# Windowed attention inside a four-layer kernel: the second query tile's scores as two block-diagonal blocks, one transposition per head and tile

## The chip, the cores and the metric

The kernel runs on all 8 cores of one Trainium2 chip. Each core computes two of the 16 sequences from beginning to end and exchanges nothing with the others. The metric is the device time of the slowest core in microseconds (us). Each core has five engines with their own instruction streams: TensorE (PE in the profile), VectorE (DVE), ScalarE (ACT), GpSimd (POOL) and SyncE (SP, which only starts DMA transfers here). They wait for one another by semaphores.

## The reference

Each sequence is 256 tokens of 256 channels. Four layers follow one another, and each ends with `x = layernorm(x + layer(x))`:

1. a selective state-space scan over the tokens (16 states for each channel);
2. a feed-forward network with ternary weights, `silu(x Wup) * (x Wgate)` and then `Wdown`;
3. attention with 16 heads of 16 channels in a sliding window, below;
4. a second feed-forward network, with full-precision weights.

```python
# C = WINDOW = 64, nc = 256 // 64 chunks of queries; each sees its own chunk of keys and the one before
kc = jnp.concatenate([kp[:, :, :-1], kp[:, :, 1:]], axis=-2)
diff = C + qa[:, None] - ka[None, :]
base = (diff >= 0) & (diff <= WINDOW)
scores = jnp.einsum('bhncd,bhnkd->bhnck', qc, kc) * SCALE
scores = jnp.where(mask[None, None], scores, -jnp.inf)
attn = jax.nn.softmax(scores, axis=-1)
out = jnp.einsum('bhnck,bhnkd->bhncd', attn, vc)
```

So a query looks at its own key and the 64 before it. A chunk of 64 queries needs 128 keys and no more.

## The kernel before, in words

A core's two sequences are numbered 0 and 1. The work is cut into pieces that are named by sequence, stage, kind and numbers: `P` is projections, `S` the scan, `A` the first feed-forward network, `B` attention, `C` the second network. `1.B.score.2.0` is sequence 1, attention, scores of unit 2, block 0. `ORDER_TEXT` (lines 45 to 138) is a table of the order in which every engine takes its pieces; after `@` stands the PSUM bank of a TensorE piece. Each engine walks through its list in order (`pieces`, line 435) and waits inside a piece for what it needs. Sequence 1 runs behind sequence 0, so that its `A` stage lies beside sequence 0's attention, and its attention beside the start of sequence 0's `C` stage.

Attention, for one sequence. `q`, `k`, `v` come from three-term products, because float32r operands are kept as a high and a low part (`hi`, `lo`). A unit `u` is four heads (64 channels), and there are four units.

- **k** (ACT L797, DVE L947): the high part of k goes to partitions 0 to 63 of `k_parts`, the low part to 64 to 127. **kx** (L537, six times on POOL, twice on DVE) multiplies it with a head mask into `Kx`, in which each of the four heads has its own 256 keys and zeros outside its channels.
- **q** (ACT L791, DVE L956): `q_hi` holds the high part twice, `q_lo` the low part over zeros.
- **score** (PE L1171 to L1173): block 0 is queries 0 to 127 by 128 keys for four heads (512 columns). Blocks 1 and 2 are queries 128 to 255 by the 192 keys from 64 on, for two heads each (384 columns). Each block is three matmuls: `q_lo`, `q_hi`, and the mask by an identity. DVE takes the maximum of each block (L975), ACT the exponential of each head (L812).
- **ptrans** (PE L1184): the probabilities are transposed, in three blocks of four 128x128 transpositions for each unit. ACT copies blocks 0 and 2 to SBUF (L822), DVE block 1 (L982).
- **pv** (PE L1209): two groups of eight heads. Each head takes 32 columns of the array, with 256 queries for the first tile of keys and 128 for the second. `rd` and `rden` bring the reciprocal sums into the same layout.
- **out_proj**, the residual and the norm, **turn** (transposition of x) and the `C` stage follow.

Other names that are needed: `down` is the projection that ends a feed-forward network; `norm`, `aggr`, `eps` and `apply` are the four steps of a layernorm on DVE, with the power by POOL (L687) between the last two; `high2` and `low2` split the three weights of the `C` stage (L444, L556).

## Time and profile before

| | |
|---|---|
| median of 3 runs | 187.45 us (186.99 to 188.5) |
| the profiled execution | 188.04 us; span of its slowest core, 4: 186.3 us |
| the other cores' spans | 183.8 to 186.2 us |
| busy, of the span | PE 149.2 (80%), DVE 144.3 (77%), ACT 124.8 (67%), POOL 96.9 (52%) |

The profile is of one execution, on its slowest core. The busy share is an average over stages that have different limits: up to some 85 us the scan keeps DVE, ACT and POOL full in turn, and from there on TensorE is the fullest. A stage is read by itself, by a table of windows, by the chain of work that ended last, and by the timelines of single engines. The difference between an execution's time and its span (1.7 us here) is start and end around it.

### The profile page before, as it was taken

To read this page: it belongs to the slowest core of one execution; us is meant where nothing else is said; L and a number is where in the kernel's file an instruction comes from. 1 tells how busy PE (TensorE), PEld (TensorE's weight loads), DVE (VectorE), ACT (ScalarE), POOL (GpSimd) and SP (SyncE) were. 2 spreads that over 40 slices of the span, in tenths; PEclk is the share of its full clock that TensorE was granted. 3 is DMA by queue.
4 is the path that set the end of the run, shared out by engine and by line. 5 is a ranking of instruction groups with operands and counts; after the bars stand their busy time and mean duration, and the time that the engine had idled before them with its cause. 6 is when DMAs were issued, how large, how long until landed. Compare 5 with 4: busy or idle time off the path is not lost.

```text
span 186.3 us, 3314 instructions; the slowest of 8 cores (183.8 to 186.3 us)
## 1 busy us (share of the span) xinstructions
PE 149.2 (80%) x1122; PEld 128.7 (69%) x1122; DVE 144.3 (77%) x278; ACT 124.8 (67%) x323; POOL 96.9 (52%) x71
## 2 busy tenths in 40 slices
PE   7855384274749942895999999999999999999990
PEld 2524283263649832884998796867879899999990
DVE  0188999879989999976489979596986767496853
ACT  2287989999986872405697988989897525445100
POOL 7303999985999994883786501127910033002021
PEclk9999879859969995798799999999999999999999
DMA  4599989571685996000000000000000000000011
GB/s 113 88 219 231 256 216 220 153 121 48 147 305 145 235 287 237 0 0 4 0 2 0 5 0 0 4 0 0 0 5 0 4 2 0 4 0 0 4 56 56
DMA packets 8672, 14.74 MB, mean 79 GB/s; under 512 B 784, under 2 KB 4560, under 8 KB 8656
## 3 DMA queue, kind: packets, MB, share of 16 engines
q1 hardware_dynamic: 8656, 14.54, 30.6%
q8 instruction: 9, 0.15, 0.3%
q14 instruction: 7, 0.06, 0.1%
HBM read 13.94 MB, written 0.59 MB: 78 GB/s over the span
## 4 chain that ended last, share of the span: by engine, by line
PE 56%; ACT 14%; DVE 13%; issue 7%; DMA 5%; POOL 3%; POOLq 0%; SPq 0%; DVEq 0%; ACTq 0%
PE ps L1035 27%; PE ps L1137 8%; ACT ps L741 6%; PE ps L1184 5%; DMA bs<-bc_rows 4%; PE ps L1209 3%; DVE hs L872 2%; PE ps L1065 2%; ACT w_raw L777 2%; PE ps L1171 2%; PE ps L1173 2%; PE ps L1172 2%; PE ps L1012 2%; PE ps L1104 2%; DVE x_tok L901 2%
## 5 line engine op out<-in xcount | busy, mean ns | idle before, releaser
L872 DVE TENSOR_TENSOR_SCAN hs<-ps,hs 128x512 f32<-128x512 f32 x24 | 28.4, 1210 | 1.8 <-ACT ps L741 1.7
L741 ACT ACTIVATE ps<-delta,A_neg 128x255 f32<-128x255 f32 x64 | 26.7, 462 | 4.5 <-DVE hs L872 4.3
L812 ACT ACTIVATE P<-ps,nb 128x128 f32<-128x128 f32 (+1 forms) x64 | 24.5, 412 | 2.0 <-DVE nb L975 1.4
L1065 PE MATMUL ps<-ident,hs 128*128 128x128 f32 x96 | 16.4, 330 | 9.0 <-POOL hs L494 9.0
L494 POOL TENSOR_TENSOR hs<-hs,cs 128x1024 f32<-128x1024 f32 x8 | 19.2, 2405 | 4.9 <-DVE hs L872 3.2
L1065 PEld LDWEIGHTS ps<-ident,hs 128*128 128x128 f32 x96 | 14.2, 174 | 9.7 <-POOL hs L494 9.7
L687 POOL TENSOR_TENSOR rstd<-var_eps,half_neg 128x2 f32<-128x2 f32 (+1 forms) x10 | 6.3, 635 | 24.1 <-DVE var_eps L895 23.8
L537 POOL TENSOR_TENSOR Kx<-k_parts,head 128x1024 fp32r<-128x1024 f32 x6 | 11.4, 1893 | 13.6 <-DVE k_parts L947 8.8
L1137 PE MATMUL ps<-w_down,h_lo 128*128 128x256 f32 x48 | 14.2, 315 | 4.6 <-DVE hid L930 4.1
L485 POOL TENSOR_TENSOR hs<-du,bs 128x1024 f32<-128x1024 f32 x4 | 9.5, 2368 | 12.5 <-DMA bs<-bc_rows 10.5
L923 DVE SCALAR_TENSOR_TENSOR th<-th,ps 128x256 f32<-128x256 f32 x32 | 13.1, 415 | 3.4 <-ACT gate L770 2.5
L768 ACT ACTIVATE th<-ps 128x256 f32<-128x256 f32 x16 | 6.2, 385 | 14.3 <-PE ps L1035 14.2
L975 DVE TENSOR_REDUCE nb<-ps 128x2 f32<-128x384 f32 (+1 forms) x24 | 13.8, 595 | 2.0 <-PE ps L1173 1.8
L812 ACT ACTIVATION_READ_ACCUMULATOR P<-ps,nb 128x1 f32 x64 | 14.3, 224 | 0.0
L1184 PE MATMUL ps<-ident,P 128*128 128x128 f32 x96 | 13.3, 275 | 0.2 <-DVE PT L982 0.2
L1137 PE MATMUL ps<-w_down,h_hi 128*128 128x256 f32 x48 | 13.4, 298 | 0.0
L1137 PEld LDWEIGHTS ps<-w_down,h_lo 128*128 128x128 f32 x48 | 9.9, 206 | 5.0 <-issue 4.2
L755 ACT ACTIVATE x_hi<-ps 128x512 fp32r<-128x512 f32 x6 | 3.6, 598 | 13.6 <-PE ps L1104 13.5
L1089 PE MATMUL ps<-ident,b_tok 128*128 128x128 f32 x40 | 7.2, 310 | 5.8 <-DVE hs L485 5.8
L1184 PEld LDWEIGHTS ps<-ident,P 128*128 128x128 f32 x96 | 11.0, 140 | 1.3 <-issue 0.6
L1035 PE MATMUL ps<-x_lo,w_up 128*128 128x256 f32 x32 | 9.3, 314 | 2.2 <-DVE hid L930 2.1
L485 DVE TENSOR_TENSOR hs<-du,ps 128x1024 f32<-128x1024 f32 x8 | 9.7, 1208 | 1.6 <-PE ps L1089 1.6
(177 smaller groups left out, 532.3 us busy)
## 6 DMA issues: line engine op xcount, KB each, us to landing
cs<-bc_rows SPq DMA_DIRECT2D x8, 256.0 KB, 7.0
gate<-bc_rows SPq DMA_DIRECT2D x8, 256.0 KB, 9.0
bs<-bc_rows SPq DMA_DIRECT2D x6, 256.0 KB, 6.8
w_raw<-wupT SPq DMA_DIRECT2D x1, 1024.0 KB, 8.3
w_raw<-wgateT SPq DMA_DIRECT2D x1, 1024.0 KB, 12.6
w_raw<-wdownT SPq DMA_DIRECT2D x1, 1024.0 KB, 11.2
w_gate<-wgT SPq DMA_DIRECT2D x1, 1024.0 KB, 9.4
w_up<-wuT SPq DMA_DIRECT2D x1, 1024.0 KB, 13.0
```

The source lines that it names most:

```text
L485: eng.tensor_tensor(hs_slots[g % STATES], du[j][:].unsqueeze(1).broadcast_to([P, 2, DH, T]), rows.unsqueeze(2).broadcast_to([P, 2, DH, T]) ...
L494: eng.tensor_tensor(hs_slots[g % STATES], hs_slots[g % STATES], cs[g % SLOTS_C][:].unsqueeze(2).broadcast_to([P, 2, DH, T]), ALU.mult).the ...
L537: eng.tensor_tensor(Kx[:, u % 2], k_parts[:, u].bitcast(F32).unsqueeze(1).broadcast_to([P, HU, T]), head[:].unsqueeze(2).broadcast_to([P, ...
L741: last = act.activation(dA[g % len(dA)][:, h, 1:], delta[j][:, h, 1:], ACT.Exp, scale=A_neg[:, h, i:i + 1])
L812: last = act.activation(dst, bank(j, "B", kind, u, b)[:, n * wid:(n + 1) * wid], ACT.Exp, bias=nb[:, u % 2, q, h:h + 1], accum_out=den[:, ...
L872: dve.tensor_tensor_scan(flat, dA[(j * NS + i) % len(dA)].rearrange("p h t -> p (h t)"), flat, 0.0, ALU.mult, ALU.add).then_inc(scn.sem, 1)
L923: dve.scalar_tensor_tensor(m, m, 1.0, pb[:, 0:T], ALU.add, ALU.mult).then_inc(mmd[f].sem, 1)
L975: dve.tensor_reduce(nb[:, u % 2, q, h0:h0 + n], bank(j, "B", kind, u, b)[:, :n * wid].rearrange("p (n w) -> p n w", n=n), AX.X, ALU.max, n ...
L1035: last = nc.tensor.matmul(dst, l, r, start=n == 0, stop=n == len(pairs) - 1)
L1065: last = nc.tensor.matmul(y[:, t * D + h * P:t * D + (h + 1) * P], hs_slots[(j * NP + n) % STATES][:, m, h, t * P:(t + 1) * P], ident[:], ...
L1137: last = nc.tensor.matmul(pb[:, 0:D], l, r, start=q == 0 and n == 0, stop=q == EK // 2 - 1 and n == len(terms) - 1)
L1184: last = nc.tensor.transpose(pb[:, n * P:(n + 1) * P], x, ident[:])
```

## The change

Keys and queries are cut so that no key outside the window is computed in the second query tile.

- Block 1 is now the whole second query tile: each half of 64 queries meets its own 128 keys (64 to 191 and 128 to 255), for four heads, in 512 columns. The two halves share one matmul: `q_second` is block-diagonal, the first half's channels and queries in the upper left 64x64 block, the second's in the lower right. As the partitions are used up by the halves, high and low parts take three matmuls. The mask takes one more for block 1, of 64 rows. In block 0 `q_lo` has 64 rows. A unit is 7 matmuls of 512 columns; it was 3 of 512 and 6 of 384.
- `k_parts` and `Kx` hold three sets of 128 keys (high over low for block 0, high and low for block 1): 1536 columns in place of 1024 for each `kx`.
- The probabilities are 128 wide for each head and tile: 8 transpositions a unit in place of 12, two copies in place of three. Each copy may stand on ACT or DVE (`copy`).
- The second query tile's pv has two halves of 64 queries. The first half needs v of tokens 64 to 191, a third tile of `Vz`, filled by two DMAs within SBUF (`vmid`, on SP).
- Copies of q and k are cut finer. The reciprocals become a piece of their own (`rden`).
- `ORDER_TEXT` is written anew for all engines, in all stages. All eight `kx` are on POOL; `high2.0` and `high2.1` go from ACT to DVE, `low2.2` from DVE to POOL.

```diff
-WIN = T - 64
+HALF = P // 2
...
+        0.A.down.0.0.2 0.A.down.0.0.3 0.A.down.0.1.0@4 0.A.down.0.1.1 0.A.down.0.1.2 0.A.down.0.1.3
+        1.S.sum.4 1.S.sum.5 1.S.sum.6 1.S.sum.7 0.B.turn.1@5 1.A.turn.0@3 0.B.k@6 0.B.q@2 1.A.ffn.0.0@5
+        1.A.ffn.0.1@4 0.B.v@3 1.A.ffn.0.2@7 1.A.ffn.0.3@1 1.A.ffn.0.4@2 0.B.score.0.0@0 0.B.score.0.1@3
...
-        mask1 = sb("mask1", [P, WIN], BF16)
-        mask0 = mask1[:, WIN - P:]
+        mask = sb("mask", [P, P + HALF], BF16)
+        mask_own = mask[:, HALF:HALF + P]
+        mask_band = mask[HALF:P, HALF:HALF + P]
+        eye_twice = sb("eye_twice", [P, P], BF16)
-        q_hi = sb("q_hi", [P, UNITS, T], F32R)
-        q_lo = sb("q_lo", [P, UNITS, T], F32R)
-        k_parts = sb("k_parts", [P, UNITS, T], F32R)
-        Kx = sb("Kx", [P, 2, HU, T], F32R)
-        Vz = sb("Vz", [P, TT, H, 2 * HC])
+        q_hi = sb("q_hi", [P, UNITS, P], F32R)
+        q_lo = sb("q_lo", [HALF, UNITS, P], F32R)
+        q_second = sb("q_second", [P, 2, UNITS, P], F32R)
+        k_parts = sb("k_parts", [P, UNITS, 3, P], F32R)
+        Kx = sb("Kx", [P, 2, HU, 3, P], F32R)
+        Vz = sb("Vz", [P, TT + 1, H, 2 * HC])
...
-                sc.wait(eng, *((j, 3 * (u - 1)) if u >= 2 else (j - 1, 3 * (UNITS - 1 + u))))
-                eng.tensor_tensor(Kx[:, u % 2], k_parts[:, u].bitcast(F32).unsqueeze(1).broadcast_to([P, HU, T]),
-                                  head[:].unsqueeze(2).broadcast_to([P, HU, T]), ALU.mult).then_inc(kx.sem, 1)
+                sc.wait(eng, *((j, 2 * (u - 1)) if u >= 2 else (j - 1, 2 * (UNITS - 1 + u))))
+                eng.tensor_tensor(Kx[:, u % 2].rearrange("p h a k -> p h (a k)"),
+                                  k_parts[:, u].rearrange("p a k -> p (a k)").bitcast(F32).unsqueeze(1)
+                                  .broadcast_to([P, HU, 3 * P]),
+                                  head[:].unsqueeze(2).broadcast_to([P, HU, 3 * P]), ALU.mult).then_inc(kx.sem, 1)
+            elif kind == "ptrans" and which != "pe":
+
+                u, b = at
+                tt.wait(eng, j, 2 * u + b + 1)
+                if j or u:
+                    ptc[b].wait(eng, j, u)
+                pv.wait(eng, *((j, 1) if u >= 2 else (j - 1, DH)))
+                copy(which, eng, (PT0, PT1)[b][:, u % 2].rearrange("p a b -> p (a b)"), bank(j, "B", kind, u, b)[:]
+                     ).then_inc(ptc[b].sem, 1)
...
+                elif kind == "vmid":
+
+                    vz.wait(sp_, j, 2)
+                    sp_.dma_start(Vz[0:HALF, TT], Vz[HALF:P, 0]).then_inc(vmid.sem, 16)
+                    sp_.dma_start(Vz[HALF:P, TT], Vz[0:HALF, 1]).then_inc(vmid.sem, 16)
...
+                    sc.wait(act, j - 1, 2 * UNITS)
+                    for odd in range(2):
+                        src = bank(j, "B", kind)[64 * odd:64 * odd + 64, :].rearrange("p (g t) -> p g t", g=DH)
+                        for rows in (slice(0, HALF), slice(HALF, P)):
+                            act.activation(q_hi[rows, odd::2], src[:, :, 0:P], ACT.Copy, scale=SCALE)
+                        for c in range(2):
+                            own = slice(c * HALF, (c + 1) * HALF)
+                            last = act.activation(q_second[own, 0, odd::2, own],
+                                                  src[:, :, P + c * HALF:P + (c + 1) * HALF], ACT.Copy, scale=SCALE)
                     last.then_inc(qh.sem, 1)
                 elif kind == "k":
                     km.wait(act, j, 1)
                     kx.wait(act, j - 1, UNITS)
-                    for half in range(2):
-                        last = act.activation(k_parts[0:64, half::2, :], bank(j, "B", kind)[64 * half:64 * half + 64, :]
-                                              .rearrange("p (g t) -> p g t", g=DH), ACT.Copy)
+                    for odd in range(2):
+                        src = bank(j, "B", kind)[64 * odd:64 * odd + 64, :].rearrange("p (g t) -> p g t", g=DH)
+                        act.activation(k_parts[0:HALF, odd::2, 0], src[:, :, 0:P], ACT.Copy)
+                        for c in range(2):
+                            last = act.activation(k_parts[c * HALF:(c + 1) * HALF, odd::2, 1],
+                                                  src[:, :, (c + 1) * HALF:(c + 1) * HALF + P], ACT.Copy)
...
-                    for half in range(2):
-                        last = dve.tensor_tensor(k_parts[64:P, half::2, :],
-                                                 bank(j, "B", kind)[64 * half:64 * half + 64, :]
-                                                 .rearrange("p (g t) -> p g t", g=DH),
-                                                 k_parts[0:64, half::2, :].bitcast(F32), ALU.subtract)
+                    for odd in range(2):
+                        src = bank(j, "B", kind)[64 * odd:64 * odd + 64, :].rearrange("p (g t) -> p g t", g=DH)
+                        dve.tensor_tensor(k_parts[HALF:P, odd::2, 0], src[:, :, 0:P],
+                                          k_parts[0:HALF, odd::2, 0].bitcast(F32), ALU.subtract)
+                        for c in range(2):
+                            rows = slice(c * HALF, (c + 1) * HALF)
+                            last = dve.tensor_tensor(k_parts[rows, odd::2, 2],
+                                                     src[:, :, (c + 1) * HALF:(c + 1) * HALF + P],
+                                                     k_parts[rows, odd::2, 1].bitcast(F32), ALU.subtract)
...
                     pb = take(j, "B", kind, u, b)
+                    keys = [Kx[:, u % 2, :, a] for a in range(3)]
+                    flat = pb[:].rearrange("p (n w) -> p n w", n=HU)
                     if b == 0:
-                        q0, k_, m_, n, wid = 0, Kx[:, u % 2, :, 0:P], mask0, HU, P
+                        nc.tensor.matmul(flat, q_hi[:, u], keys[0], start=True, stop=False)
                     else:
-                        q0, k_, m_, n, wid = P, Kx[:, u % 2, 2 * b - 2:2 * b, T - WIN:T], mask1, 2, WIN
-                    dst = pb[:, :n * wid].rearrange("p (n w) -> p n w", n=n)
-                    nc.tensor.matmul(dst, q_lo[:, u, q0:q0 + P], k_, start=True, stop=False)
-                    nc.tensor.matmul(dst, q_hi[:, u, q0:q0 + P], k_, start=False, stop=False)
-                    nc.tensor.matmul(dst, ident_b[:], m_[:].unsqueeze(1).broadcast_to([P, n, wid]),
-                                     start=False, stop=True).then_inc(sc.sem, 1)
+                        first = bank(j, "B", kind, u, 0)[:].rearrange("p (n w) -> p n w", n=HU)
+                        nc.tensor.matmul(first, q_lo[:, u], keys[0][0:HALF], start=False, stop=False)
+                        nc.tensor.matmul(flat, eye_twice[HALF:P], mask_band.unsqueeze(1).broadcast_to([HALF, HU, P]),
+                                         start=True, stop=False)
+                        nc.tensor.matmul(first, ident_b[:], mask_own.unsqueeze(1).broadcast_to([P, HU, P]),
+                                         start=False, stop=True).then_inc(sc.sem, 1)
+                        for n, (q, k_) in enumerate(((1, 1), (0, 2), (0, 1))):
+                            last = nc.tensor.matmul(flat, q_second[:, q, u], keys[k_], start=False, stop=n == 2)
+                        last.then_inc(sc.sem, 1)
                 elif kind == "ptrans":
                     u, b = at
-                    ex.wait(pe, j, 3 * u + min(b + 2, 3))
+                    ex.wait(pe, j, 2 * u + b + 1)
                     pb = take(j, "B", kind, u, b)
-                    if b < 2:
-                        src = [x for h in (2 * b, 2 * b + 1) for x in (P0[:, u % 2, h], P1[:, u % 2, h, 0:P])]
-                    else:
-                        src = [P1[:, u % 2, h, P:T] for h in range(HU)]
-                    for n, x in enumerate(src):
-                        last = nc.tensor.transpose(pb[:, n * P:(n + 1) * P], x, ident[:])
+                    for h in range(HU):
+                        last = nc.tensor.transpose(pb[:, h * P:(h + 1) * P], (P0, P1)[b][:, u % 2, h], ident[:])
                     last.then_inc(tt.sem, 1)
                 elif kind == "rd":
 
@@ -1195,20 +1213,21 @@
                 elif kind == "pv":
 
                     g = at[0]
-                    ptd.wait(pe, j, 2 * g + 2)
-                    pta.wait(pe, j, 4 * g + 4)
+                    for copied in ptc:
+                        copied.wait(pe, j, 2 * g + 2)
                     if g == 0:
-                        vz.wait(pe, j, 2)
+                        vmid.wait(pe, j, 32)
                     pb = take(j, "B", kind, g)
+                    tiles = ((0, slice(0, P), PT0, slice(0, P)), (TT, slice(P, P + HALF), PT1, slice(0, HALF)),
+                             (1, slice(P + HALF, T), PT1, slice(HALF, P)))
                     for n in range(2):
-                        for t in range(TT):
+                        for i, (t, cols, probs, qs) in enumerate(tiles):
                             for pr in range(HG // 2):
                                 h = 2 * pr + n
                                 u, m = h // HU, h % HU
-                                cols, probs = (slice(0, T), PT0) if t == 0 else (slice(P, T), PT1)
                                 last = nc.tensor.matmul(pb[32 * pr:32 * pr + 32, cols], Vz[:, t, g * HG + h],
-                                                        probs[:, u, m], start=n == 0 and t == 0,
-                                                        stop=n == 1 and t == 1)
+                                                        probs[:, u, m, qs], start=n == 0 and i == 0,
+                                                        stop=n == 1 and i == 2)
```

How the table moves the work, at three places. TensorE, end of the scan: the transposition of sequence 0's x, that of sequence 1's x (L1104, L1121 in the new file) and the first matmuls of `0.B.k`. Before, the first of the two transpositions stands alone, and the other follows behind the 12 matmuls of k:

```order
L1065 MATMUL ps<-ident,hs 128x128 x16
L1065 MATMUL ps<-ident,th 128x128 x8
L1104 MATMUL ps<-ident,x_tok 128x128 x4
L1035 MATMUL ps<-x_hi,w_qkv_lo 128x256
L1035 MATMUL ps<-x_lo,w_qkv_hi 128x256
```

```order
L1082 MATMUL ps<-ident,hs 128x128 x24
L1082 MATMUL ps<-ident,th 128x128 x8
L1121 MATMUL ps<-ident,x_tok 128x128 x8
L1052 MATMUL ps<-x_hi,w_qkv_lo 128x256
L1052 MATMUL ps<-x_lo,w_qkv_hi 128x256
```

Now both transpositions stand ahead of k.

TensorE, between the end of `1.A.down` (L1137, L1154 in the new file) and the start of `1.B.k` (L1035, L1052), the last rows of each; before:

```order
L1137 MATMUL ps<-w_down,h_hi 128x256
L1171 MATMUL ps<-Kx,q_lo 128x384
L1172 MATMUL ps<-Kx,q_hi 128x384
L1173 MATMUL ps<-mask,ident_b 128x384
L1184 MATMUL ps<-ident,P 128x128 x4
...
L1104 MATMUL ps<-ident,x_tok 128x128 x4
L1184 MATMUL ps<-ident,P 128x128 x4
L1171 MATMUL ps<-Kx,q_lo 128x384
L1172 MATMUL ps<-Kx,q_hi 128x384
L1173 MATMUL ps<-mask,ident_b 128x384
L1184 MATMUL ps<-ident,P 128x128 x4
L1035 MATMUL ps<-x_hi,w_qkv_lo 128x256
```

```order
L1154 MATMUL ps<-w_down,h_hi 128x256
L1202 MATMUL ps<-ident,P 128x128 x4
L1186 MATMUL ps<-Kx,q_hi 128x512
L1202 MATMUL ps<-ident,P 128x128 x4
L1189 MATMUL ps<-Kx,q_lo 128x512
L1190 MATMUL ps<-mask,eye_twice 128x512
L1192 MATMUL ps<-mask,ident_b 128x512
L1195 MATMUL ps<-Kx,q_second 128x512 x3
L1121 MATMUL ps<-ident,x_tok 128x128 x4
L1202 MATMUL ps<-ident,P 128x128 x4
L1052 MATMUL ps<-x_hi,w_qkv_lo 128x256
```

Before, four score blocks and two groups of four transpositions stand between `down` and the transposition of x, and one block with two groups between that and k. Now it is one unit of scores with two groups, and then a single group.

POOL, from `low2.0` (L556, L565 in the new file) to the power of sequence 0's attention norm (L687, L704); before and now:

```order
L556 TENSOR_TENSOR w_gate_lo<-w_gate,w_gate_hi 128x2048
L537 TENSOR_TENSOR Kx<-k_parts,head 128x1024 x2
L526 TENSOR_TENSOR h_lo<-hid,h_hi 128x512 x2
L537 TENSOR_TENSOR Kx<-k_parts,head 128x1024
L526 TENSOR_TENSOR h_lo<-hid,h_hi 128x512
L687 TENSOR_TENSOR rstd<-var_eps,half_neg 128x2
L537 TENSOR_TENSOR Kx<-k_parts,head 128x1024 x2
L556 TENSOR_TENSOR w_up_lo<-w_up,w_up_hi 128x2048
L537 TENSOR_TENSOR Kx<-k_parts,head 128x1024
L687 TENSOR_TENSOR rstd<-var_eps,half_neg 128x2
```

```order
L565 TENSOR_TENSOR w_gate_lo<-w_gate,w_gate_hi 128x2048
L535 TENSOR_TENSOR Kx<-k_parts,head 128x1536 x2
L524 TENSOR_TENSOR h_lo<-hid,h_hi 128x512
L535 TENSOR_TENSOR Kx<-k_parts,head 128x1536
L524 TENSOR_TENSOR h_lo<-hid,h_hi 128x512
L535 TENSOR_TENSOR Kx<-k_parts,head 128x1536
L704 TENSOR_TENSOR rstd<-var_eps,half_neg 128x2
L565 TENSOR_TENSOR w_up_lo<-w_up,w_up_hi 128x2048
L535 TENSOR_TENSOR Kx<-k_parts,head 128x1536 x4
L704 TENSOR_TENSOR rstd<-var_eps,half_neg 128x2
```

`w_up_lo` now stands ahead of the first `kx` of sequence 1, and all four of them follow in a row.

## Rows read from the trace of the kernel before

**Rows 1.** Page, TensorE's busy tenths in 40 slices of the span.
```profile
PE   7855384274749942895999999999999999999990
```

**Rows 2.** Windows: stretch, us, busy us of each engine (instructions), granted clock, DMA.
```profile
80.00:90.00 10.00, 7.48 (x51) 6.80 (x51) 6.05 (x20) 2.40 (x2) 6.42 (x5) 0.85 0.01 2
...
120.00:130.00 10.00, 9.83 (x108) 7.27 (x100) 7.45 (x14) 9.35 (x38) 5.13 (x3) 1.00 0.00 0
```

**Rows 3.** Chain that ended last, 86 to 90 us: start, length, work.
```profile
86.71 2.62 PE ps L1035 x12
89.34 0.85 PE ps L1104 x4
```

**Rows 4.** The same chain, TensorE's pieces of attention.
```profile
98.01 0.23 PE ps L1171
...
99.65 0.18 PE ps L1171
...
107.36 0.44 PE ps L1184 x4
...
119.43 1.48 PE ps L1209 x32
...
124.75 0.22 PE ps L1192 x2
...
134.26 1.76 PE ps L1035 x8
```

**Rows 5.** The same chain across sequence 1's norm, and at the end.
```profile
107.80 2.39 PE ps L1137 x20
...
115.86 3.14 PE ps L1035 x24
...
143.08 3.08 PE ps L1035 x24
...
178.95 0.43 DVE x_tok L937
```

**Rows 6.** Timeline, VectorE and TensorE: start, length, operation, idle time before.
```profile
86.38 0.99 DVE L901 TENSOR_SCALAR x_tok<-ps,mv,rstd 128x256 f32<-128x256 f32 x2
118.83 1.39 DVE L947 TENSOR_TENSOR k_parts<-ps,k_parts 64x512 fp32r<-64x512 f32 x2 [1.47 <-ACT k_parts L797]
119.36 1.24 PEld L1209 LDWEIGHTS ps<-PT,Vz 128*32 128x32 f32 x32 [0.17 <-issue]
120.80 0.20 PEld L1184 LDWEIGHTS ps<-ident,P 128*128 128x128 f32 x2 [0.20 <-issue]
123.28 0.48 PE L1171 MATMUL ps<-Kx,q_lo 128*128 128x512 f32 x1
```

**Rows 7.** Timeline, ScalarE and POOL, sequence 1's k and first Kx.
```profile
117.59 1.20 ACT L797 ACTIVATE k_parts<-ps 64x512 fp32r<-64x512 f32 x2
120.30 1.89 POOL L537 TENSOR_TENSOR Kx<-k_parts,head 128x1024 fp32r<-128x1024 f32 x1 [7.55 <-DVE k_parts L947]
125.06 0.37 ACT L812 ACTIVATE P<-ps,nb 128x128 f32<-128x128 f32 x1 [0.46 <-DVE nb L975]
...
125.42 0.36 ACT L812 ACTIVATE P<-ps,nb 128x128 f32<-128x128 f32 x1
128.61 4.58 POOL L556 TENSOR_TENSOR w_up_lo<-w_up,w_up_hi 128x2048 fp32r<-128x2048 f32 x1
140.29 0.42 ACT L812 ACTIVATE P<-ps,nb 128x192 f32<-128x192 f32 x1
```

**Rows 8.** Chain that ended last, its store of B and C rows.
```profile
6.42 1.70 DMA bc_rows<-o_ch
```

**Rows 9.** Groups by form, 86 to 150 us: busy us, mean ns, idle before.
```profile
L998 DVE TENSOR_TENSOR o_ch<-ps,rd_ch 128x256 f32<-128x256 f32 x4 | 1.7, 418 | 0.0
L828 ACT ACTIVATE rd_ch<-ps 128x256 f32<-128x256 f32 x4 | 1.6, 403 | 0.0
L444 DVE CAST w_down<-w_down 128x2048 fp32r<-128x2048 f32 x1 | 1.2, 1220 | 0.0
```

264 lines of the change are left out of this document (121 added, 143 removed).

## Prediction

> **What bounds the kernel now.** The page comes first, in its 40 slices [rows 1]: from the 20th slice on PE reads 9, and only the last slice is empty. The windows say the same in numbers and show what else is full [rows 2]: between 120 and 130 us PE is busy for 9.8 of 10 us at full granted clock, ACT for 9.35, DVE for 7.45. Then the chain of waits. From the first `k` of attention (86.71 us [rows 3]) to the last `down` (178.95 [rows 5]) it is nearly all TensorE. It leaves it in one place: sequence 1's norm between 110.19 us, where the 20 matmuls from 107.80 end, and 115.86, where `1.B.k` starts [rows 5]. Those 5.67 us are a chain through DVE, POOL and ACT, and other TensorE work lies beside them. So time on TensorE counts in full outside that stretch. In it nothing counts that is taken from TensorE; it only leaves a hole.
>
> **Prices on TensorE, from start to start in the chain** [rows 4]. A matmul of 512 columns is 0.23 us, of 384 columns 0.18, a group of four transpositions 0.44, a group of pv 1.48, the transposition of the reciprocals 0.22, the eight float32 matmuls of 256 columns 1.76, or 0.22 each.
>
> *Scores.* A unit was 3 x 0.23 + 6 x 0.18 = 1.77 us. Now it is seven of 512 columns. Two of them use 64 of the 128 rows each (`q_lo` the lower rows, the band mask the upper ones) and write different banks. No row shows two such matmuls together. The nearest is pv, where four heads each take a quarter of the columns: its 16 matmuls are 32 passes, which one after the other would be 16 x 0.22 + 16 x 0.11 = 5.3 us, and take 1.48. So parts of the array do run beside each other, and I take the pair as one slot. Going over to part of the array and back has a price as well: the weight loads stand idle for 0.17 us ahead of pv and for 0.20 behind it [rows 6], about 0.06 more than the usual distance of transpositions (0.11). Six slots and two changes: 6 x 0.23 + 0.12 = 1.50, or 0.27 saved a unit. The ends are 1.38 (changes free) and 7 x 0.23 + 2 x 0.20 = 2.01 (no pair, changes dear).
>
> *Transpositions.* Three groups a unit become two, 0.44 saved a unit, the surest term.
>
> *pv.* In 1.48 us each quarter does four passes of 256 columns and four of 128: 4 x 0.22 + 4 x 0.11 = 1.32, which leaves 0.16, or 0.02 for each pass. Now it is 4 x 0.11 + 8 x 0.055 + 12 x 0.02 = 1.12, 0.36 saved. The ends are 0.99 (by columns alone) and 2.2 (48 passes at today's 1.48 / 32 = 0.046). I take 1.12, as the columns explain nine tenths of today's time. The Trainium skill (TensorEngine Tiling (Array Packing), Instruction Overhead and Key Properties) speaks against this cut: each matmul has about 60 cycles of overhead, so that a dimension that is already small should not be cut, and a change of tiling mode drains the array. [...]
>
> **The sum, along TensorE's time.**
>
> 1. *Up to the end of `1.A.down`.* Both transpositions of x now stand ahead of `0.B.k`, and the second waits for DVE's apply of sequence 1, which ends at 86.38 + 0.99 = 87.37 [rows 6]. Before, k (2.62) and then the transposition (0.85) ended at 90.19 [rows 3]; now they end at 87.37 + 0.85 + 2.62 = 90.84, **+0.65**. Those 12 matmuls take 0.22 each against 0.12 later, as the granted clock is at its lower level, 1.2 GHz, for a part of that window (0.85 on the mean [rows 2]); at full clock throughout the term would be -0.9. Scores of three blocks of 512 and four of 384 (9 x 0.23 + 12 x 0.18 = 4.2) become three units (4.5), **+0.3**. Three groups of transpositions become one, **-0.9**. Together 0.
> 2. *The norm of sequence 1.* 5.67 us as before, **0**. Ahead of x's transposition TensorE has 2 x 0.44 + 1.50 = 2.4 us of other work in place of 3.1, and behind it 0.44 in place of some 1.4: over 1.5 us of the saving are idle time here. ACT would have to be late for more. A score block is 4 x 0.36 = 1.4 us on ACT (125.06 to 125.42 [rows 7]); behind the copy of `0.B.ptrans.0.1`, which TensorE makes by 110.6, stand two of them ahead of x_hi, so ACT is there at 114, when x's transposition is ready.
> 3. *From `1.B.k` (115.86) to the first matmul of the last stage (143.08)* [rows 5]. 17 groups of transpositions become 12, **-2.2**; four units of scores, **-1.1**; three pv, **-1.1**; `1.B.rd.1` now stands ahead, **+0.2**. And a new wait. From the end of k on TensorE (12 of 24 matmuls of 3.14 us, 117.43) to the first `Kx` (120.30 + 1.89 = 122.19) it was 4.8 us [rows 7]. ACT's two copies (1.20) become six of half the size: 0.40 by its row of 256 columns [rows 9], in which neighbours overlap, 0.33 taken, 2.0 in all. DVE's two (1.39 [rows 6]) become six, 0.42 by the row [rows 9], 0.35 taken, 2.1. POOL's `kx` has 1536 columns, 1.5 x 1.89 = 2.84. That is 0.8 + 0.7 + 0.95 more: the first `Kx` is there at 124.6 us. TensorE is there at 119.0 + 1.12 (pv) + 4 x 0.44 + 0.22 + 1.42 (v, 12 matmuls) = 123.5; before, it began these scores at 123.28 [rows 6]. **+1.1**. Together -3.1.
> 4. *The last stage.* One pv and one `rd` less in it, **-0.6**; its own 36 us of TensorE are untouched.
>
> The sum is 0 + 0 - 3.1 - 0.6 = **-3.7 us**: 188.04 becomes 184.3 for the profiled execution. It stood 0.6 above the median, so the median goes from 187.45 to **183.8**.
>
> **What is costed at nothing, and its cover.** `w_up_lo` (4.58 [rows 7]) stands ahead of sequence 1's `kx` on POOL; its high part is made on DVE (1.22 [rows 9]) right behind x_lo at 115.8, so it ends near 121.7, when `k_parts` is ready (121.5): if either is later, it shows at once, one for one. The three other `kx` follow at 2.84 each, the last ends near 133, and TensorE asks for it near 133. `low2.2` on POOL is needed only by the last stage's `down`, many us behind its first matmul. `vmid`: two small DMAs; the nearest row is a small store of 1.70 us [rows 8]. On SP they stand behind loads that have ended long before (DMA share 0.00 to 0.01 [rows 2]), nothing but the output stores is behind them, and v is copied about 7 us ahead of its first pv. ACT's exponentials of sequence 1 begin near 125.9, and eight blocks of 1.4, a copy and `rd` make 137.7; before, the last began at 140.29 [rows 7]. The last stage would start at 140: 2 us of slack. DVE has fewer maxima and copies, and pays for it with the two casts.
>
> **Rivals.**
>
> - *The holes fill.* With less waiting on `Kx` and with TensorE at full clock at the first k (-1.1 and -1.5 against the sum), pv by columns (-0.5): -6.8, or 180.7; half of it gives **182**. For it: every engine has less to do. Against it: the norm's 5.67 us are latency, and the order has little to put there.
> - *The attention becomes a chain of small steps.* The copies of k cost 0.40 and 0.42 each in place of 0.33 and 0.35 (+0.8), `w_up_lo` comes late (+0.5), and the last stage's x_lo stands behind `rden.1` on DVE, so that it waits for the last exponential, and the 2 us of slack are gone (+1.4): -1.0, or **186.5**. For it: ACT's 9.35 of 10 us [rows 2]. Against it: ACT's own work shrinks by some 2 us.
> - *Part of the array is dear*, the side of slower. One mechanism: matmuls on a part of the rows or columns are paid by the instruction, and each change empties the array. A unit of scores is 2.01 in place of 1.50 (seven units, as the eighth lies in the norm's hole: 3.6 more), pv 2.2 in place of 1.12 (four, 4.3 more): -3.7 + 7.9 = +4.2, **191.7**; with the pv alone +0.6. It decides from 5.6 us of extra price on, the gain and 1.9 more, some 70% of these ends. For it: the idle weight loads [rows 6]. Against it: pv's 1.32 of 1.48 us.
> - *The pair does not run as a pair*: a unit is 7 x 0.23 + 0.12 = 1.73, hardly anything is saved on scores, 7 x 0.23 = 1.6 of the sum is gone, 185.4. It lies in the forecast's own bounds.
>
> **Chances and range.** A measurement of this kernel tells about 1% (1.9 us) from no change: faster is below 185.6, slower above 189.3. The forecast (182.8 to 185.6) has 0.42, the filled holes 0.18, the chain of small steps, 185.6 to 189.3, 0.27 with what part of the dear array falls there, the dear array beyond it 0.13. So faster 0.60, same 0.27, slower 0.13. The range goes from 181.0 (0.05 below) to 189.5 (0.12 above).
>
> **What would show it.** (a) The groups of transpositions: 64 in place of 96 at 0.44 for four. (b) A unit of scores in the chain: 1.5, against 1.73 or 2.0; `q_lo` and the band mask should start nearly together. (c) pv in the chain: 1.1, against 2.2. (d) `1.B.k` within half a us of 115.9, with more idle PE ahead of it. (e) The first scores of sequence 1 released by `Kx`, near 124.6. (f) The last stage's first matmul near 140, and from there 36 us as before. A scan stage that ends other than at 86 us would come from the rewritten order, which I cost at nothing outside these places, and would make the sum wrong without a step of it failing.

## The result, and the profile after

| | before | after |
|---|---|---|
| median | 187.38 us (4 runs) | **195.71 us** (193.85 to 196.25, 4 runs) |
| ratio | | **1.0421** [1.0347, 1.0494]: slower |
| profiled execution | 188.04 us, span 186.3 | 193.85 us, span 192.1 |

The ratio and its interval are worked out over the fast runs, those in which no die ran at a lower clock, and not as the quotient of the two medians (1.044).

183.8 us was predicted, with a range up to 189.5. The page of the changed kernel, TensorE's and POOL's tenths, its clock, the DMA share, and three groups of instructions (busy us, mean ns, idle time before them):

```profile
PE   7929747463859954793998998889799999999990
POOL 6405429999699998594649882469741374036031
PEclk9985576888589997599699999799999999999998
DMA  4381796864924569800001100000200000000002
...
L492 POOL TENSOR_TENSOR hs<-hs,cs 128x1024 f32<-128x1024 f32 x8 | 19.3, 2407 | 11.0 <-DMA cs<-bc_rows 6.0
L535 POOL TENSOR_TENSOR Kx<-k_parts,head 128x1536 fp32r<-128x1536 f32 x8 | 22.0, 2747 | 5.9 <-DVE k_parts L966 4.2
...
L834 ACT ACTIVATE P<-ps,nb 128x128 f32<-128x128 f32 x64 | 22.5, 383 | 2.6 <-DVE nb L996 2.4
```

Where [rows 1] had a row of nines from the 20th slice on, there are now eights in the 22nd and from the 25th to the 27th, and a seven in the 29th. And POOL waited 6.0 us for a transfer in the scan. Three cuts of the span tell where the time went; each is the start of a group of matmuls (`0.B.k`, `1.B.k`, the last stage's first), read on all eight cores. The table has median and, in brackets, lowest and highest of the cores; 2.1 us of the span follow behind its last column.

| us | first k at | first k to `1.B.k` | `1.B.k` to the last stage | last stage to VectorE's last step |
|---|---|---|---|---|
| before | 86.3 (85.3 to 86.8) | 28.2 (27.6 to 29.15) | 27.2 (27.20 to 27.25) | 41.1 |
| after | **93.2** (91.5 to 93.9) | 28.0 (28.0 to 29.65) | 27.6 (27.55 to **28.4**) | 40.2 |

So 6.9 us were lost ahead of the first matmul of attention, in the scan, which the prediction had costed at nothing. And attention, which should have given 3.7, gave nothing. The chain of waits of after shows the first loss (start, length, work):

```profile
15.29 1.86 PE ps L1052 x4
...
17.18 0.38 ACT o_ch L728
...
17.58 0.32 SPq L632
...
18.40 8.92 DMA cs<-bc_rows
...
27.45 2.35 POOL hs L492
```

L632 is the store of sequence 1's B and C rows, `1.P.rows`. It waits for ScalarE's copy (L728), and in the new order of SyncE's queue the loads of `0.S.B.5`, `0.S.C.1` and `0.S.C.2` stand behind it. POOL's second product with rows of C (`cs`) needs one of them, at 27.45 us. In the kernel before the chain has sequence 0's store in this place [rows 8], and a load for POOL behind it. Sequence 1's store is issued at 11.41 there, 6.2 us earlier:

```profile
8.52 8.27 DMA bs<-bc_rows
```

```profile
11.41 0.32 SPq L623 DMA_DIRECT2D bc_rows<-o_ch  x1
```

The waits by engine, of after again, say the same as its chain (total us, times, longest):

```profile
SPq L632 <- ACT o_ch L728: 11.3, 2, 7.6
...
POOL hs L492 <- DMA cs<-bc_rows: 6.0, 1, 6.0
```

ScalarE is late with the copy because TensorE now makes these rows (`1.P.bcproj`, 15.29 us) behind the second `spread`; the copy starts 0.03 us behind the end of these matmuls. ScalarE's own order has `0.S.dA.0`, `dA.1` and `1.P.xproj` ahead of the copy as well, but the chain shows no wait for them.

### The profile page after: what moved, and what is told of

Its sections match the earlier page's. It is cut to its first block, busy times and chain, and to the rows that moved or that the text cites. A ratio compares the mean times of both kernels' runs of the same rounds, so it can differ in the third digit from the quotient of the medians.

```text
span 192.1 us, 3367 instructions; the slowest of 8 cores (191.0 to 192.1 us)
## 1 busy us (share of the span) xinstructions
PE 151.6 (79%) x1138; PEld 130.5 (68%) x1138; DVE 145.4 (76%) x279; ACT 119.9 (62%) x333; POOL 115.2 (60%) x78
## 4 chain that ended last, share of the span: by engine, by line
PE 45%; DVE 17%; ACT 15%; issue 11%; POOL 5%; DMA 5%; SPq 0%; POOLq 0%; DVEq 0%
PE ps L1052 24%; PE ps L1154 6%; DMA cs<-bc_rows 5%; ACT ps L758 4%; DVE hs L886 3%; PE ps L1195 2%; PE ps L1202 2%; PE ps L1121 2%; PE ps L1029 2%; DVE x_tok L915 2%; PE ps L1192 1%; DVE x_lo L923 1%; DVE th L886 1%; ACT q_hi L808 1%; PE ps L1189 1%
## 5 line engine op out<-in xcount | busy, mean ns | idle before, releaser
L535 POOL TENSOR_TENSOR Kx<-k_parts,head 128x1536 fp32r<-128x1536 f32 x8 | 22.0, 2747 | 5.9 <-DVE k_parts L966 4.2
L834 ACT ACTIVATE P<-ps,nb 128x128 f32<-128x128 f32 x64 | 22.5, 383 | 2.6 <-DVE nb L996 2.4
L1082 PE MATMUL ps<-ident,hs 128*128 128x128 f32 x96 | 15.1, 314 | 5.2 <-POOL hs L492 5.2
L704 POOL TENSOR_TENSOR rstd<-var_eps,half_neg 128x2 f32<-128x2 f32 (+1 forms) x10 | 6.3, 635 | 20.0 <-DVE var_eps L909 19.8
L1082 PEld LDWEIGHTS ps<-ident,hs 128*128 128x128 f32 x96 | 13.3, 166 | 6.0 <-POOL hs L492 6.0
L1154 PE MATMUL ps<-w_down,h_lo 128*128 128x256 f32 x48 | 13.7, 305 | 1.8 <-DVE hid L944 1.8
L1154 PE MATMUL ps<-w_down,h_hi 128*128 128x256 f32 x48 | 13.3, 298 | 0.0
L1052 PE MATMUL ps<-x_lo,w_up 128*128 128x256 f32 x32 | 9.4, 313 | 4.9 <-DVE hid L944 4.6
L1106 PE MATMUL ps<-ident,b_tok 128*128 128x128 f32 x40 | 8.9, 366 | 5.0 <-DVE hs L483 2.7
L996 DVE TENSOR_REDUCE nb<-ps 128x4 f32<-128x512 f32 x16 | 10.7, 685 | 1.6 <-PE ps L1192 1.4
L575 POOL TENSOR_TENSOR h<-th,gate 128x512 f32<-128x512 f32 x4 | 5.3, 1330 | 10.6 <-DVE th L937 10.5
L1154 PEld LDWEIGHTS ps<-w_down,h_lo 128*128 128x128 f32 x48 | 10.0, 209 | 2.1 <-issue 2.0
L1106 PEld LDWEIGHTS ps<-ident,b_tok 128*128 128x128 f32 x40 | 6.6, 192 | 6.1 <-issue 4.8
L1052 PEld LDWEIGHTS ps<-x_lo,w_up 128*128 128x128 f32 x32 | 6.3, 196 | 6.0 <-DVE hid L944 5.3
```

The lines of the kernel that those rows point to most:

```text
L535: eng.tensor_tensor(Kx[:, u % 2].rearrange("p h a k -> p h (a k)"), k_parts[:, u].rearrange("p a k -> p (a k)").bitcast(F32).unsqueeze(1) ...
L834: last = act.activation((P0, P1)[b][:, u % 2, h], bank(j, "B", kind, u, b)[:, h * P:(h + 1) * P], ACT.Exp, bias=nb[:, u % 2, b, h:h + 1], ...
L996: dve.tensor_reduce(nb[:, u % 2, b], bank(j, "B", kind, u, b)[:].rearrange("p (n w) -> p n w", n=HU), AX.X, ALU.max, negate=True).then_inc ...
L1052: last = nc.tensor.matmul(dst, l, r, start=n == 0, stop=n == len(pairs) - 1)
L1082: last = nc.tensor.matmul(y[:, t * D + h * P:t * D + (h + 1) * P], hs_slots[(j * NP + n) % STATES][:, m, h, t * P:(t + 1) * P], ident[:], ...
L1106: last = nc.tensor.transpose(ps[BANK_B][:, m * T + t * P:m * T + (t + 1) * P], row, ident[:])
```

## Experiments on the scan

All ratios are to the kernel before, measured beside it. "Old" and "new" name the orders of before and of the change.

**The two halves of the change apart.** The order's tables are cut where attention begins: once the changed kernel with the old scan order, once the kernel before with the new one.

> The changed kernel's attention and last stage, with the order of before on every engine for the projections, the scan and sequence 0's first network (TensorE and ScalarE up to 0.B.turn.1, VectorE up to 1.A.eps.0, SyncE up to the last weight; POOL's is the same anyway). 1.A.turn.0 still stands ahead of 0.B.k. Theory A (the loss is in the rewritten order of the scan stage): the first k starts near 88.4 us instead of 92.8, since the apply of sequence 1 ends at 87.4 as before and the transposition follows; 4.3 us less than the changed kernel, about 191.4. Theory B (the loss is in the attention's own steps, and the scan's lateness only takes up slack): within 1.5 us of the changed kernel, 194 to 196.

> The kernel before, with the changed kernel's order for the projections, the scan and sequence 0's first network alone. Theory A: the scan ends some 3.6 to 4.2 us later (x_lo of sequence 0 at 90.6 instead of 86.4), all of it on the path: 191 to 191.6. Theory B: 187.4 to 188.5, the delay is made up behind it.

Measured: **1.0116** [1.0072, 1.0159] and **1.0339** [1.0295, 1.0383]. The old attention with the new scan is 6.2 us slower, with no matmul of it changed: the most of the loss has nothing to do with blocks of 64 queries. The theory on the scan's order has it, though its size was set too low.

**One piece of SyncE's queue in the changed kernel.**

```
-0.S.C.0 1.P.rows 0.S.B.5 0.S.C.1 0.S.C.2
+0.S.C.0 0.S.C.1 0.S.C.2 1.P.rows 0.S.B.5
```

> The changed kernel with one move on SyncE: the store of sequence 1's B and C rows (1.P.rows, which waits for ScalarE's copy until 17.2 us, before 11.0) stands behind the loads 0.S.C.1 and 0.S.C.2, no longer ahead of them. Theory A with its narrow cause (a queue in order, with a late piece at its head, holds back the loads of C; POOL waited 6.0 us for the one that landed at 27.3): POOL's second product starts near 22 us instead of 27.4, and 3 to 4 us come back, 191.5 to 192.7. Theory A without that cause (the order of ScalarE and TensorE in the scan is what costs): under 1 us comes back. Theory B: no difference.

Measured 192.04 us, **1.0243** [1.0196, 1.0289]: 3.7 us of it. POOL's second product with `cs` starts at 22.57 us in place of 27.45, and the first k comes at 88.8 us (median) in place of 93.2.

**All of the new scan order but SyncE's**, in the kernel before.

> The kernel before with the changed kernel's scan order of TensorE, ScalarE and VectorE, but with its own order of SyncE's queue (with all of them it was 1.0339). Theory Q (the queue does it: the store of 1.P.rows stands ahead of loads of B and C that POOL's products wait for): the ratio is 1.000 to 1.010. Theory E (the other engines' order costs on its own: 1.P.bcproj behind the second spread makes 1.P.rows late wherever it stands): 1.012 to 1.03, and the first k of attention comes 2 to 5 us later than with the old order.

**1.0157** [1.0128, 1.0186], first k at 87.7. So the queue's order is half of it, and the rest is in the other engines. Here other loads stand behind the late store, and the chain runs through one of them:

```profile
15.61 0.38 ACT o_ch L712
16.01 0.32 SPq L624
...
17.82 12.63 DMA gate<-bc_rows
...
30.47 1.80 POOL hs L486
```

**The late rows alone, and everything but them** (both in the kernel before, SyncE's order old). The edit of the second, in TensorE's table; ScalarE's copies go along. The first has the upper line's order, and all else old.

```
-1.P.xproj 0.S.spread.0 0.S.spread.1 1.P.bcproj 1.P.dtproj
+1.P.xproj 1.P.bcproj 0.S.spread.0 0.S.spread.1 1.P.dtproj
```

> The kernel before with one piece of the new scan order: sequence 1's B and C rows are made later (TensorE's 1.P.bcproj behind the second spread, ScalarE's copies of 1.P.xproj and 1.P.bcproj behind dA.1), so that their store is issued near 16 us in place of 11.4; SyncE's order as before. With the whole new order of TensorE, ScalarE and VectorE the kernel was at 1.0157. Theory R (this one delay does it, since loads of B and C for POOL stand behind the store in SyncE's queue): 1.010 to 1.018. Theory O (the many small moves of products, dbu and dA do it): 0.998 to 1.006.

> The complement: the kernel before with the new scan order of TensorE, ScalarE and VectorE except that those rows are made early, as before (SyncE's order as before); with them late it was at 1.0157. Theory R: 0.998 to 1.006, and the first k of attention comes 1.4 us or more earlier than there (median of the cores 87.7, before 86.3). Theory O: 1.010 to 1.018.

The first gave no ratio: its four runs lie between 189.64 and 199.95 us. Its profiled one, at 189.64, has the first k at 87.6 (up to 89.8), which fits the late store but is one execution. The complement is clear: **0.9961** [0.993, 0.9991], first k at **84.9**. With the rows early the new scan order of the three engines is no loss but brings the first k 1.4 us earlier than the old one on the median core (0.7 us by the ratio). Their small moves, taken together, were a gain, and one of them cost more than all the rest brought.

**The same in the changed kernel**, attention untouched, and SyncE's queue in the order of before.

> The changed kernel itself (1.0421), with one piece undone: sequence 1's rows are made early (1.P.bcproj right behind 1.P.xproj on TensorE, both copies ahead of dA.0 on ScalarE) and SyncE's queue has the order of before. Everything else, attention and its order too, is the change. Theory R (the late store of these rows is the whole loss of the scan): the first k of attention comes at 85 to 87 us in place of 93, and the ratio falls to 1.002 to 1.012, what the blocks of attention lose by themselves. Theory O (other moves of the scan order count too): 1.015 to 1.025.

188.88 us, **1.0063** [1.0029, 1.0097], first k at 86.1. Its chain runs through sequence 0's load again, as before, and POOL's second product with `cs` starts at 21.82 in place of 27.45; the chain of this run, then POOL's timeline in it and in the changed kernel:

```profile
8.24 8.57 DMA bs<-bc_rows
```

```profile
21.82 2.35 POOL L491 TENSOR_TENSOR hs<-hs,cs 128x1024 f32<-128x1024 f32 x1 [0.17 <-POOL hs L491]
```

```profile
27.45 2.35 POOL L492 TENSOR_TENSOR hs<-hs,cs 128x1024 f32<-128x1024 f32 x1 [5.99 <-DMA cs<-bc_rows]
```

The scan's loss is settled: the late store, and where it stands in the queue. How SyncE's new order does with the rows early was not run. What is left is a loss of 0.6%, with the scan's small gain in it; with the old scan order it was 1.2%. That loss is attention's.

## Experiments on attention

**TensorE was relieved, and stood idle instead.** Windows over `1.B.k` to the last stage, before (core 4) and after (core 0): us, then busy us and count of PE, PEld, DVE, ACT, POOL, granted clock, DMA.

```profile
115.86:143.08 27.22, 27.05 (x255) 21.52 (x255) 20.64 (x45) 24.74 (x98) 10.87 (x5) 1.00 0.01 2
```

```profile
121.61:149.21 27.60, 24.11 (x276) 19.12 (x277) 21.73 (x46) 23.56 (x105) 16.26 (x6) 1.00 0.05 11
```

Busy time fell by 2.94 us, and 3.49 us are idle where 0.17 were. The timeline of that core names the six places (start, length, operation, idle time before it and who ended it); they sum to 3.48:

```profile
128.21 0.63 PE L1202 MATMUL ps<-ident,P 128*128 128x128 f32 x4 [1.20 <-DVE k_parts L966]
129.09 0.39 PE L1052 MATMUL ps<-w_qkv_lo,x_hi 128*128 128x256 f32 x1 [0.25 <-ACT PT L442]
130.93 0.63 PE L1202 MATMUL ps<-ident,P 128*128 128x128 f32 x4 [0.16 <-DVE q_second L978]
136.25 0.50 PE L1189 MATMUL ps<-Kx,q_lo 64*128 64x512 f32 x1 [1.32 <-ACT P L834]
145.46 1.09 PE L1228 MATMUL ps<-PT,Vz 128*32 128x128 f32 x48 [0.39 <-issue]
149.21 0.35 PE L1052 MATMUL ps<-x_hi,w_gate_lo 128*128 128x256 f32 x1 [0.16 <-DVE x_lo L923]
```

The slowest core, 3, has the second loss of this stretch: 28.3 us in place of 27.6, as k and q took it 4.55 us, not 3.07.

**The second transposition of x behind `0.B.k`**, on the changed kernel with the old scan order. This version (1.0085, below "the base") carries the next four.

> The same, and 0.B.k stands ahead of 1.A.turn.0 on TensorE, as before. Theory A: the first k starts at 86.7 us, 1.7 us ahead of the run with the transposition in front; 189.7 to 190.5. What then remains over 187.4 is the attention's own loss. Theory B: no difference to the run with the transposition in front, above 194.

188.92 us, **1.0085** [1.0049, 1.012], beside 1.0116 with it ahead: 0.3 us by the medians, less than the 0.65 of the sum, and within the intervals.

**A slow copy on VectorE.** In the changed kernel's profile, VectorE and POOL at the start of sequence 1's scores:

```profile
120.12 0.29 DVE L1007 COPY rden_x<-rden 128x256 f32<-128x256 f32 x1
...
128.74 8.51 POOL L535 TENSOR_TENSOR Kx<-k_parts,head 128x1536 fp32r<-128x1536 f32 x3 [1.55 <-DVE k_parts L966]
...
131.76 2.76 DVE L1007 COPY rden_x<-rden 128x256 f32<-128x256 f32 x1
134.55 1.29 DVE L996 TENSOR_REDUCE nb<-ps 128x4 f32<-128x512 f32 x2
135.28 0.37 ACT L834 ACTIVATE P<-ps,nb 128x128 f32<-128x128 f32 x1 [2.42 <-DVE nb L996]
```

The same copy takes 0.29 us at 120.12 and 2.76 at 131.76, where it began 0.14 us behind the start of POOL's second product (131.62 to 134.37) and ended 0.15 us behind its end. The first maxima (nb) stand behind it on VectorE, ScalarE is idle for 2.42 us, and TensorE for the 1.3 above. Two edits of `rden_x`, on different versions: a two-input operation on VectorE (`tensor_tensor(wide, wide, max)`) on the base, and the copy on ScalarE on the version with the filled pauses (below, 1.0046).

> As the version with the earlier scan order and 0.B.k ahead of 1.A.turn.0 (188.92 us), but VectorE makes rden_x by a tensor_tensor of two equal inputs (max) instead of a copy. In that version the copy of 128 x 256 took 2.81 us where it takes 0.29 elsewhere, and ended when POOL's second Kx did. Theory L (VectorE's fast copy and POOL's product lock each other out of SBUF, and a two-input operation is not in that lock): rden_x takes 0.3 to 0.6 us, the first maxima of sequence 1 come some 1.7 us earlier (128.0 in place of 129.7), TensorE's idle 1.33 us in front of the second scores of the second unit goes, and the time falls by 1.0 to 1.5 us to 187.4 to 187.9. Theory W (the instruction stood for another reason, a semaphore or the bank, and the release is what took so long): it still ends with POOL's Kx, time 188.9. Should ScalarE be the engine that holds these scores, rden_x is short but the time stays at 188.5 to 188.9.

> As the version with the filled pauses (1.0046 of the kernel before), but rden_x of sequence 0's second half is made by ScalarE, directly ahead of its first exponentials of sequence 1, instead of by VectorE (2.83 us there at 125.94, while POOL makes Kx). The run with a two-input operation on VectorE left it at 2.96 us. Theory L2 (any VectorE operation with both sides in SBUF stands still beside POOL's product, one with a side in PSUM does not, and ScalarE is outside of it): ScalarE's copy takes 0.3 to 0.5 us, the first maxima of sequence 1 start 1.5 to 2.6 us earlier relative to k than 12.4 us, the 1.34 us of idle TensorE ahead of the second scores of unit 1 goes, the stretch from 1.B.k to the last stage falls from 27.65 to 25.8 to 26.6 us, and the time to 0.995 to 1.000 of the kernel before. Theory W2 (the maxima wait for something else as well, and rden_x only stands ahead of it): the stretch stays within 0.4 us of 27.65 and the ratio at 1.003 to 1.006.

The first changed nothing, **1.0088** [1.0052, 1.0124] beside 1.0085:

```profile
126.45 2.96 DVE L1007 TENSOR_TENSOR rden_x<-rden 128x256 f32<-128x256 f32 x1
```

The second took it away, **0.998** [0.9955, 1.0005] beside 1.0046, and the stretch fell from 27.65 to 26.4 us on every core:

```profile
126.92 0.41 ACT L830 ACTIVATE rden_x<-rden 128x256 f32<-128x256 f32 x1
```

My first theory, that a two-input operation is outside the lock, fell: elsewhere that form takes 0.42 us. The second, that any operation of VectorE between SBUF and SBUF stands still beside POOL's product, held for these two forms, but is too wide. VectorE's copies from PSUM do not stand still (0.68 us for 128x512 under a running Kx), and neither do the norm's statistics, which read SBUF: 0.41 to 0.43 us each beside POOL's product and elsewhere, here two of them in the kernel before.

```profile
80.45 2.36 POOL L494 TENSOR_TENSOR th<-th,gate 128x1024 f32<-128x1024 f32 x1 [0.17 <-POOL hs L494]
81.26 0.75 DVE L883 BATCH_NORM_STATS2 stats<-x_tok 128x6 f32<-128x256 f32 x2
```

By the Trainium skill (SBUF — State Buffer, SBUF: two separate sides), VectorE in its two-port mode, or with two inputs in SBUF beside a GpSimd operation that reads SBUF, and GpSimd take one pair of ports as an exclusive lock, and whichever comes second blocks until the other's instruction is over. The rows agree, in both forms. The trace of the kernel before had a two-input case already, in the scan, and both sides of it: VectorE first (0.67, and POOL's product 2.73 in place of 2.36), then POOL first (2.83 in place of 0.67).

```profile
66.89 0.67 DVE L526 TENSOR_TENSOR h_lo<-hid,h_hi 128x512 fp32r<-128x512 f32 x1
67.06 2.73 POOL L494 TENSOR_TENSOR hs<-hs,cs 128x1024 f32<-128x1024 f32 x1 [0.30 <-DVE hs L872]
69.76 2.33 POOL L485 TENSOR_TENSOR th<-du,bs 128x1024 f32<-128x1024 f32 x1
69.81 2.83 DVE L526 TENSOR_TENSOR h_lo<-hid,h_hi 128x512 fp32r<-128x512 f32 x1 [0.45 <-ACT h_hi L444]
```

**The pair of 64 rows.** A unit of scores in the chain, first the base (L1185 `q_hi`, L1188 `q_lo` with the band mask beside it, L1191 the other mask, L1194 the second tile), then with all seven matmuls on 128 rows:

```profile
138.20 0.23 PE ps L1185
138.43 0.32 PE ps L1188
...
138.79 0.39 PE ps L1191
139.18 0.70 PE ps L1194 x3
```

```profile
138.50 0.23 PE ps L1187
138.73 0.24 PE ps L1190
138.97 0.23 PE ps L1191
139.20 0.22 PE ps L1193
139.42 0.69 PE ps L1196 x3
```

> As the version at 188.92 us, but no matmul of the scores is on 64 rows: q_lo is 128 rows high with the upper 64 zero, and so is the matrix that adds the band mask, so that a unit is seven matmuls of 128 rows and 512 columns. In that version the pair starts 0.41 us behind the matmul before it and the one behind it starts 0.42 us later, where 512 columns are 0.23. Theory D (each change between 128 and 64 rows costs 0.19 us, 0.38 a unit, more than the one slot of 0.23 that the pair saves): a unit takes 7 x 0.23 = 1.61 in place of 1.77, eight units at most 1.3 us less, 187.6 to 188.3 with what falls in idle time. Theory P (the pair pays, as the prediction had it, and the 0.19 is there for q_lo and the mask without a change of rows too): a unit is 1.9 to 2.0, time 189.8 to 190.5.

1.69 us with the pair, 1.61 without it (1.77 in the sum's account of before, 1.50 predicted). The two do run together, but the slots at the two changes are 0.36 and 0.39 long in place of 0.23. Pairing saves 0.23 and pays 0.29. The edit still gave nothing: **1.0093** [1.0056, 1.013], and on the cores at full clock the stretch is 27.56 in place of 27.60. In this stretch TensorE's work is not what bounds it.

**The clock.** Six matmuls of 512 columns whose results are overwritten, in the two pauses of the norm (three ahead of `1.B.turn.1`, three ahead of `1.B.k`).

```
-                    xn[k].wait(pe, j, 1)
                     pb = take(j, "ABC"[k], kind, k)
+                    fill(pb, 3 if (j, k) == (1, 1) else 0)
+                    xn[k].wait(pe, j, 1)
...
                     if kind == "k":
+                        fill(pb, 3 * j)
                         xl[1].wait(pe, j, 1)
```

> As the version at 188.92 us, but with six matmuls of 512 columns whose results are written over: three ahead of 1.B.turn.1 and three ahead of 1.B.k, in the 0.84 and 0.81 us in which TensorE stands idle there. Theory C (TensorE was busy for 3.8 of 5.45 us in the norm of sequence 1, where it was busy for 5.2 of 5.66 before the change, and for that the chip grants 1.2 GHz until 119.9 us): with the idle time filled, the 24 matmuls of k and q take 3.1 us as before in place of 4.55, and the time is 1.0 to 1.4 less, 187.5 to 187.9. Theory T (the clock has nothing to do with these two pauses): 188.9, and up to 189.4 if the matmuls stand in the way.

**1.0046** [1.0009, 1.0084]. This overlaps the base's interval; the gain is shown by the durations below, not by the ratio alone. Windows 110 to 120 us, the base and this one:

```profile
110.00:120.00 10.00, 8.35 (x48) 6.94 (x47) 7.16 (x18) 7.36 (x33) 3.62 (x3) 0.83 0.00 0
```

```profile
110.00:120.00 10.00, 9.64 (x89) 7.28 (x90) 7.35 (x18) 8.33 (x37) 3.62 (x3) 1.00 0.00 0
```

Over all runs the 24 matmuls of `1.B.k` and `1.B.q` took either 3.07 us or about 4.55, the latter at a granted 1.2 GHz for most of them. With TensorE idle twice for 0.8 to 0.9 us ahead of them it was 4.55 on 19 of 56 cores (seven kernels), with the pauses filled on none of 56 (seven kernels), and with the old attention, with pauses of 0.26 and 0.20, on none of 48 (six kernels, the one before among them). The unfilled pauses and the work between them are the same on all 56 cores to a tenth of a us, so for each core it is a toss, 1.5 us the loss, and the kernel's time is that of its slowest core. The first k has the same two values, 27.6 or 29.15 us from there to `1.B.k` in the kernel before.

**All three edits together**, before `rden_x` was understood:

> The three edits together on the version at 188.92 us. If all three theories hold and the gains lie behind each other on TensorE (-1.2, -1.1, -1.2): 185.4, 185.0 to 186.2, about 1% faster than the kernel before. If VectorE or ScalarE becomes the bound of sequence 1's attention as soon as one of them is taken away: 186.5 to 187.5.

**1.0071** [1.003, 1.0111]: no gain over the filled pauses alone; `rden_x` was still 2.96 us long.

**Halves.** `k` and `q` are handed over twice, for units 0 and 2 and for units 1 and 3, and `w_up_lo` stands behind the four Kx.

```
-                kc.wait(eng, j, 1)
+                kc.wait(eng, j, min(u, 1) + 1)
...
-                    kh.wait(dve, j, 1)
                     for odd in range(2):
+                        kh.wait(dve, j, odd + 1)
```

> As the version with the filled pauses, but the copies of k and of q are handed over in two halves (units 0 and 2, units 1 and 3): VectorE begins on the first half when ScalarE has copied it, POOL's first Kx when VectorE has it, and TensorE's first scores need only the first half of q; w_up_lo (4.58 us on POOL) stands behind sequence 1's four Kx instead of ahead of them. Theory H (behind k the change made a chain of twelve small copies and a longer product, 9.3 us from 1.B.k to the end of the first Kx, against 6.3 before, and the first scores wait for its end): the first Kx is there at 6.4 to 7.0 us, the first scores 2 us earlier, and the stretch from 1.B.k to the last stage falls by 1.0 to 2.0 us; ratio 0.996 to 1.000. Theory S (the exponentials are the bound from there, and they begin when rden_x is done, not when the scores are): rden_x meets another Kx, the stretch falls by less than 0.7 us.

185.98 us, **0.9948** [0.9912, 0.9984], stretch 26.31. The first two Kx are made from 119.73 on, 4.2 us behind k, and `rden_x`, still on VectorE, now meets only the end of the second:

```profile
119.73 5.63 POOL L534 TENSOR_TENSOR Kx<-k_parts,head 128x1536 fp32r<-128x1536 f32 x2 [7.06 <-DVE k_parts L965]
...
125.09 0.41 DVE L1006 COPY rden_x<-rden 128x256 f32<-128x256 f32 x1
```

> The filled pauses, matmuls of the scores on 128 rows throughout, rden_x on ScalarE and the halves together. If the losses found in sequence 1's attention (scores at the old price, 1.1; rden_x beside Kx, 1.3; the late first Kx, 2) lie behind each other: the stretch from 1.B.k to the last stage is 23.5 to 25 us in place of 27.65, and the ratio 0.98 to 0.99, the first version faster than the kernel before. If ScalarE's exponentials are the bound of that stretch: 25.5 to 26.5 us and 0.992 to 0.998.

**0.997** [0.9938, 1.0002], stretch 26.39. The gains do not lie behind each other. In that stretch ScalarE is now busy for 23.9 of 26.4 us, as much as TensorE (24.0), and has no pause from its first exponential at 126.6 to 134.5 us (core 0).

**Controls and the last wait.** The halves in the kernel before, and two of ScalarE's copies of transposed probabilities moved to VectorE.

> The kernel before (none of the change in it), with its copies of k and q handed over in two halves as in the version that is at 0.9948. It tells whether that version's gain belongs to the blocks of 64 queries or only to the halves. Theory I (the halves alone shorten k to Kx by half of ScalarE's 1.20 and of VectorE's 1.39, and the kernel before gains as much): 1.B.k to the last stage falls from 27.2 by 0.5 to 1.3 us, ratio 0.993 to 0.997, the same as the version with the blocks. Theory N (in the kernel before TensorE has work until Kx is there and no wait is left to take): within 0.3 us, ratio 0.998 to 1.002, and the blocks are worth the 0.5% by themselves.

> As the version with filled pauses and halves (0.9948), but two of the copies of transposed probabilities (sequence 0, units 2 and 3, 0.60 us each) are made by VectorE instead of ScalarE. TensorE waits 1.31 us for one of them ahead of 1.B.v there, and VectorE is idle for 1.57 us at that time. Theory A (ScalarE bounds the stretch from 1.B.k on, since the change's 14 copies of k and q are on it): the stretch falls from 26.3 to 24.9 to 25.6 us, ratio 0.987 to 0.992. Theory K (the next wait is POOL's Kx of units 2 and 3, 2.75 us each behind the scores that free their buffer): less than 0.4 us, ratio 0.993 to 0.996.

The kernel before gains nothing from the halves: **0.9991** [0.996, 1.0022], stretch 27.25, as TensorE has work there until Kx comes. With the copies on VectorE it is **0.9929** [0.9896, 0.9962], in the interval of 0.9948, and the stretch is 26.32 as it was. TensorE's 1.31 us for ScalarE's copy went, and 1.48 us came in their place:

```profile
125.19 0.63 PE L1209 MATMUL ps<-ident,P 128*128 128x128 f32 x4 [1.48 <-DVE q_second L978]
```

Neither theory named that: the parts of q stand behind `o_ch` on VectorE, which waits for ScalarE.

**Both stretches together.**

> The version with blocks, filled pauses, halves and two copies on VectorE (0.9929), with the scan order of the run at 0.9961: the changed kernel's order of TensorE, ScalarE and VectorE, sequence 1's rows made early, SyncE's queue as in the kernel before. If the two gains are on stretches that follow each other (the first k 1.4 us earlier on the median of the cores; the blocks' stretches as they are): ratio 0.984 to 0.992. If the scan's gain is eaten, as TensorE's scan work then ends in another place against the products of POOL and VectorE: 0.992 to 0.996.

**185.73 us, 0.991** [0.9876, 0.9944]: blocks of 64, filled pauses, halves, two copies on VectorE, the new scan order with early rows. It beats both kernels: 0.9% ahead of the kernel before, and 10 us (195.71 to 185.73) ahead of the change as it was given.

## Why the prediction missed

- **The scan, 6.2 us of 8.3 by the times** (1.0339 with the old attention), 6.9 by the start of the first k. The step that failed is the one that was not taken: "rewritten order, which I cost at nothing outside these places". I noted that a scan ending other than at 86 us would break the sum, but gave it no rival, price or chance. What it needed was there: in the order, the store of `1.P.rows` ahead of three loads and its producer moved back on TensorE and ScalarE; in the trace of before, 8.3 us for such a load with POOL waiting for it. I went through SyncE's queue for `vmid` only.
- **(a) Transpositions**: 64 groups in place of 96, 0.44 each. Right.
- **(b) Scores**: 1.69, not 1.50. The pair runs as a pair; the term mis-sized is the change of rows, 0.12 for two taken, 0.29 measured. Seven units make 1.3 us. The 0.12 came from idle weight loads beside pv [rows 6], the nearest row and not a near one.
- **(c) pv**: 1.09 in the chain, 1.12 predicted. Right; that part of my slower rival fell with it, as it needed 2.2.
- **(d) The norm**: between its pauses it is as predicted, but I wrote that a hole costs nothing. Two holes of 0.83 us put the clock on a toss that costs 1.5 us. [rows 2] had 0.85 in one window and 1.00 in the other, and I used it as given.
- **Step 1**, both turns ahead of k: predicted to start the first k 1.5 us later. With early rows it comes at 86.1 in the change and 84.9 with the old attention, 1.2. Right in size. But the sum had TensorE make this up by the end of `1.A.down`, and it did not. On the cores whose first k ran at full clock, the time from its start to that end was 21.9 us before (four cores) and is 22.5 now (six), where the terms give 21.0 at that clock (0.35 for the transposition moved out, 0.9 for the groups, 0.3 more scores). Three units at 1.69 are some 0.6 of the 1.5 us missing. Another 0.7 is a wait that no term had (core 0): `0.B.score.0.1` takes the PSUM bank of `0.B.v`, 3, and TensorE waits for VectorE's copy out of it. No run moved it.

```profile
104.20 0.49 PE L1189 MATMUL ps<-Kx,q_lo 64*128 64x512 f32 x1 [0.66 <-DVE Vz L988]
```

- **(e) The first Kx**: predicted 8.7 us behind `1.B.k`, and 9.3 on cores at full clock (10.05 on core 3). 0.6 too low: VectorE's six operations took 2.6 us, one behind the other, where 2.1 stood; ScalarE's six took 2.1, 2.0 given. And the wait was another one. TensorE did not wait for `Kx`: it came to these scores 0.4 us after `Kx` was there (9.7 us behind `1.B.k`, core 0). It had lost its 1.20 us (1.1 in the sum) ahead of `0.B.ptrans.3.0`, the first of the six rows above, which takes k's PSUM bank, 5, and waits for VectorE's last part of k. The size was right by luck.
- **(f) The last stage**: 0.92 less from its first matmul to VectorE's last step, 0.6 predicted. But its start was to come 24.1 us behind `1.B.k`, and came at 27.6. TensorE's busy time fell by 2.9 where the terms said 4.2, and the idle time rose by 3.3 where they said 1.1.
- **`rden_x` beside Kx, 1.2 us**, was in no rival, though the trace of before had the like at 69.81 us. The edit makes POOL's four products 2.75 us long and sets them in a row, and puts a copy from SBUF to SBUF on VectorE into that row.
- The rival "chain of small steps" named what happened in attention, late copies of k and a late start for ScalarE, with a price of 2.7 us on the forecast. With the old scan order attention was 2.2 us slower than before (1.0116), not 3.7 faster: 5.9 would have been right. By the cores' medians that version is 1.2 us later at the first k, 0.9 longer from there to `1.B.k` (its first k ran at the lower clock on all eight cores, before on four), 0.35 longer behind it and 0.85 shorter in the last stage, 1.6 together.

## What to carry to other kernels

When a change comes with a rewritten order, price the order by itself, first the stores and loads in SyncE's queue: a store that waits for a late producer held every load behind it here. Work taken from the fullest engine is a gain only if the engines that feed it get no more instructions; here TensorE lost 2.9 us of work and gained 3.3 of waiting. And before a pair of small matmuls is set side by side, set the slots of the two changes against the one that the pair saves.

## What the runs showed of the hardware

- A VectorE operation of 128x256 floats between SBUF and SBUF went from 0.29 to 2.8 us (copy) and from 0.42 to 2.96 (two inputs) beside POOL's product and ended with it; copies from PSUM did not (0.68 for 128x512 either way), nor did the norm's statistics (0.41 to 0.43), nor ScalarE's copy (0.41).
- The other way round, POOL's product took 2.73 us in place of 2.36 where VectorE's two-input operation had begun first.
- Going from 128 rows to 64 and back on TensorE lengthened the two slots by 0.13 and 0.16 us (0.36 and 0.39 in place of 0.23).
- Two pauses of 0.8 to 0.9 us on TensorE were followed by a granted 1.2 GHz on 19 of 56 cores, and on none of 56 when six matmuls without use filled them. In the changed kernel the engine had been busy for 3.8 of the 5.45 us ahead, on every core.
- A store in SyncE's queue that waited for its copy until 17.58 us (11.41 before) moved the use of a load behind it from 21.8 to 27.45 us.
